# The interpolation of a pair moved two turns ahead of its own, and both residual sums put at one turn

### Which function is being tuned?

```python
x = x + _L0_conv_ref(_gn(x), ...)      # x: (8, 256, 64, 64) f32
x = x + _L1_conv_ref(_gn(x), w_off, b_off, w)

# _modulated_dcn, inside layer 1
v = (samp(y0, x0) * ((1 - ly) * (1 - lx))[:, None] + samp(y0, x0 + 1) * ((1 - ly) * lx)[:, None]
     + samp(y0 + 1, x0) * (ly * (1 - lx))[:, None] + samp(y0 + 1, x0 + 1) * (ly * lx)[:, None])
v = v * mask[:, None]
return jnp.einsum('bckhw,ock->bohw', v, w.reshape(w.shape[0], C, KK))
```

### Which lines change?

For pair m of an image, the order of steps before was: lerp(m), a fill, turn(m-1), the gathers of pair m+4 (numbered by single gathers in the code), scale(m+2), a fill. It becomes: lerp(m+1), two fills, turn(m), the gathers of pair m+5, scale(m+3). So between lerp(m) and turn(m) lie four fills and one other lerp where three fills and one other lerp lay; between scale(m) and lerp(m) lie two fills where three lay; between turn(m-3) and lerp(m) lie two fills where three lay. The second residual sum of a chunk moves one turn earlier, to the turn at which TensorE contracts the second half of the chunk's last tap. No instruction is added or taken away.

```diff
-            steps.append(("lerp", b, m))
+            interpolate(m + 1)
             done = fill(2 * m + 1, done)
-            steps.append(("turn", b, m - 1))
-            if m > 0:
-                steps.append(("gather", b, 2 * (m - 1) + NG, 2 * m + NG))
-            scale(m + 2)
             done = fill(2 * m + 2, done)
-        steps.append(("turn", b, PAIRS - 1))
+            steps.append(("turn", b, m))
+            steps.append(("gather", b, 2 * m + NG, 2 * m + 2 + NG))
+            scale(m + 3)
...
                     if t == 1 and pair == 0 and u > 8:
-                        add_residual(b * NCH + c - 1, 0)
-                    elif t == 1 and pair == 1 and u > 8:
-                        add_residual(b * NCH + c - 1, 1)
+                        for oh in range(2):
+                            add_residual(b * NCH + c - 1, oh)
```

More of the change, by code:

```diff
@@ L354, in scale, with interpolate @@
                 steps.append(("scale", b, m, not offsets_run[0]))
+        def interpolate(m):
+            if m < PAIRS:
+                steps.append(("lerp", b, m))
         steps.append(("gather", b, 0, NG))
@@ L359, in order_of_steps @@
         done = fill(0, done)
+        interpolate(0)
+        scale(2)
         for m in range(PAIRS):
-            steps.append(("lerp", b, m))
+            interpolate(m + 1)
             done = fill(2 * m + 1, done)
-            steps.append(("turn", b, m - 1))
-            if m > 0:
-                steps.append(("gather", b, 2 * (m - 1) + NG, 2 * m + NG))
-            scale(m + 2)
             done = fill(2 * m + 2, done)
-        steps.append(("turn", b, PAIRS - 1))
+            steps.append(("turn", b, m))
+            steps.append(("gather", b, 2 * m + NG, 2 * m + 2 + NG))
+            scale(m + 3)
         steps.append(("conv.end", b))
```

### Where does the old version spend its time?

One profiled execution on the slowest core, in us unless ns is written; L12 is line 12 of the kernel. 1 busy time (PEld: TensorE's weight loads), 2 busy tenths in 40 slices (PEclk: granted clock), 3 DMA queues, 4 the chain that ended last, 5 costly groups with the idle time before them and its releaser, 6 DMA issues. The chain is left out here.

```text
span 5063.1 us, 80271 instructions
## 1 busy us (share of the span) xinstructions
PE 4816.1 (95%) x26864; PEld 2658.8 (53%) x26864; DVE 4324.9 (85%) x11040; ACT 2344.8 (46%) x5584; POOL 2260.6 (45%) x2311
## 2 busy tenths in 40 slices
PE   7889999999999999999999999999999999988999
PEld 4545554555545555455554555545555455544555
DVE  6848888888988889888898888988888988888887
ACT  2244444344443444534444344443444444455766
POOL 0004444444444444444444444444444444446776
PEclk9999999999999999999999999999999999999999
DMA  5447888888788788978889788897878977889999
GB/s 181 150 152 254 277 287 306 298 277 283 267 328 283 267 286 276 334 270 272 285 277 336 259 278 285 282 339 251 287 274 283 336 254 275 272 284 382 382 398 362
DMA packets 490804, 1446.79 MB, mean 286 GB/s; under 512 B 47380, under 2 KB 117404, under 8 KB 490140
## 3 DMA queue, kind: packets, MB, share of 16 engines
q0 software_dynamic: 331776, 1208.11, 67.8%
q1 hardware_dynamic: 158620, 233.55, 13.0%
HBM read 1309.08 MB, written 132.39 MB: 285 GB/s over the span
## 5 line engine op out<-in xcount | busy, mean ns | idle before, releaser
L883 POOL DMA_INDIRECT G<-table,IDX x2304 | 2259.7, 981 | 2763.1 <-DVE V L1566 2027.9
L902 PE MATMUL ps<-VT,s_wconv 128*128 128x512 f32 x4608 | 2253.3, 612 | 45.8 <-DVE R L1343 38.4
L1566 DVE SCALAR_TENSOR_TENSOR V<-G,WT,V 128x256 f32<-128x256 f32 x4320 | 1892.9, 479 | 115.8 <-DVE V L1566 4.1
L1283 ACT ACTIVATE VT<-ps 128x512 f32<-128x512 f32 x1152 | 686.3, 596 | 2206.5 <-PE ps L1122 2181.2
L902 PEld LDWEIGHTS ps<-VT,s_wconv 128*128 128x128 f32 x4608 | 816.9, 192 | 854.6 <-issue 815.3
L1553 DVE SCALAR_TENSOR_TENSOR V<-G,WT 128x256 f32<-128x256 f32 x2304 | 1010.5, 478 | 160.5 <-ACT G L1269 116.4
L1269 ACT ACTIVATE G<-G,WT 128x256 f32<-128x256 f32 x1872 | 851.5, 499 | 62.2 <-DMA G<-table,IDX 61.4
L1122 PEld LDWEIGHTS ps<-s_ident,V 128*128 128x128 f32 x4320 | 539.5, 142 | 646.4 <-issue 643.2
L1303 DVE TENSOR_TENSOR E<-ps,s_band 128x512 f32<-128x512 f32 x1024 | 648.4, 682 | 224.5 <-PE ps L964 143.9
L1122 PE MATMUL ps<-s_ident,V 128*128 128x128 f32 x4320 | 656.3, 275 | 45.7 <-DVE V L1566 44.6
L940 PE MATMUL ps<-XN,s_wqk 128*128 128x512 f32 x1024 | 487.1, 604 | 12.4 <-ACT XN L1182 11.7
(11 more groups left out here) (109 smaller groups left out, 2982.5 us busy)
## 6 DMA issues: line engine op xcount, KB each, us to landing
table<-E SPq DMA_DIRECT2D x256, 256.0 KB, 7.2
G<-table,IDX POOLq DMA_INDIRECT x2304
X<-in_x SPq DMA_DIRECT2D x64, 512.0 KB, 8.5
G<-in_x SPq DMA_DIRECT2D x56, 512.0 KB, 4.3
x<-X SPq DMA_DIRECT2D x56, 512.0 KB, 6.9
R<-x SPq DMA_DIRECT2D x56, 512.0 KB
out<-R SPq DMA_DIRECT2D x56, 512.0 KB, 6.5
out<-X SPq DMA_DIRECT2D x8, 512.0 KB, 7.6
```

The lines of the kernel that those rows point to most:

```text
L883: e.indirect_dma_start(G[a % NG][:, :], None, T[b % 2], bass.IndirectOffsetOnAxis(ap=IDX[:, col:col + 1], axis=0)).then_inc(d_g[a % NG], 16)
L902: mm = e.matmul(CV[oh][:, :], s_wconv[:, h, t, oh * P:(oh + 1) * P], VT[U % 2][:, h, :], start=(t == 0 and h == 0), stop=(t == 8 and h == 1))
L1283: e.activation(VT[U % 2][:, :, 2 * P * pair:2 * P * (pair + 1)], BK[banks.place[use]][:, :].rearrange("p (h n) -> p h n", h=2), ACT.Copy). ...
L1566: e.scalar_tensor_tensor(vt[:, :], gt[:, q * C:(q + 1) * C], WT[:, col, q:q + 1], vt[:, :], ALU.mult, ALU.add).then_inc(lerp[q - 1], 1)
```

### How long did it take before?

| what | before |
|---|---|
| time, median of 3 | 5065.91 us (5062.95 to 5066.83) |
| the profiled execution | 5064.89 us, span 5063.1 us |
| granted TensorE clock, mean | 0.988 |
| TensorE busy | 4816.1 us, 95% |
| VectorE busy | 4324.9 us, 85% |
| ScalarE busy | 2344.8 us, 46% |
| GpSimd busy | 2260.6 us, 45% |
| gather queue's packets | 67.8% of 16 DMA engines |

### Did it help?

The edit cost 1.7% of the run time.

The changed kernel takes 5151.89 us (median of 8 runs, 5148.97 to 5154.37) against 5063.62 us before (8 runs, 5062.95 to 5066.83): a ratio of 1.0173, 95% interval 1.0162 to 1.0184. It is slower by 88 us, where 5032 us, some 32 us less than before, was forecast. The profiled execution has a span of 5146.8 us and a granted clock of 0.982, where it had 5063.1 us and 0.988.

A forecast was written before the change was run, and what follows sets the result against it. TensorE was taken to bound the kernel where the change acts. Steady-stretch terms -25, -10, -12 and +12 gave -35 us, scaled to seven images about -40, less a little returning as other waits: 5032 us, range 4990 to 5085.

The forecast's parts named there:

- TensorE bounds the kernel: From 900 to 4500 us TensorE is busy about 578 of every 600 us, so only its idle time can be won.
- the last image neither gains nor loses: From about 4500 us on, DMA engines are busy 0.98 of the time, and no order of steps helps there.
- The wait for the lerp ahead of the transposes: Steady stretch: TensorE's 29.3 us wait should mostly go, by 25 us, with the lerp half a period further ahead.
- The residual sum's wait: Steady stretch, ahead of a contraction: perhaps a third of TensorE's 30.9 us goes, entered as -10 us.
- Slow matmuls: Matmuls after a TensorE pause run slowly; each long wait avoided is worth about 1.4 us more, -12 us in all.
- The step that failed: Lerp and turn at one place between the fills: waits inside fills for masked products, 12.7 us, may shrink.
- The way to the other side: VectorE, held at each of 56 chunks' second sum, reaches fills late; TensorE loses 1 us net a chunk: 5100 us; slower 0.25.
- The loss of VectorE's lead: VectorE may run ahead of TensorE by less, waiting at sums when it leads: 12 us of new TensorE idle.

### Why was the prediction wrong?

The main cause of the outcome is the place of each turn's contraction, 1.9 us of TensorE's work that waits for nothing in the fills. Between two turns TensorE does two fills (the steps of layer 0 and of the next image's offsets) in either order, but the new order moves the contraction by one fill, to the place where the lerp stands. The fills are chains that go from TensorE to VectorE or ScalarE and back. From its old place the contraction covered the wait for several of these answers; at its new one TensorE stood and waited: the listed waits in the fills grew from 119.5 to 192.7 us in all. With the contraction alone put back at the end of the first fill, and the lerp, the transposes, the eviction, the scaling and both residual sums left where the change had put them, the kernel took 5075.21 us (ratio to before 1.0021), against 5151.89 us for the whole change.

Point by point:

- That TensorE bounds the kernel was right, and so was that the last image neither gains nor loses: from the first to the last eviction of that image it took 387 us before and 388 us after.
- The wait for the lerp ahead of the transposes was forecast to fall by 25 us in the steady stretch, as the lerp stood further ahead. It fell by 2.0, from 29.3 to 27.3 us, in 16 waits instead of 42. The distance in the list grew by one fill, but in the same stretch VectorE was itself held for longer: 159.6 us at scaled rows and 103.1 us at contractions, where it was 70.7 and 53.1 us. That this used up the distance is read from the traces and was not tried.
- The residual sum's wait was forecast to fall by 10 us and fell by 12.6, from 30.9 to 18.3 us. Only this term was of the right size.
- Slow matmuls were forecast to cost 12 us less, at a price of 1.4 us that was read behind a wait of 2.50 us, though the waits for the lerp were at most 1.9 us. TensorE's busy time for the same matmuls grew by 17.4 us, and the mean granted clock fell from 0.988 to 0.982. The contractions took 0.612 us each in both kernels; slower were matmuls of the fills, those to queries and keys (0.604 to 0.613 us) and those of the offsets, which follow the transposes of the padded image (0.600 to 0.623 us).
- The step that failed: "VectorE's lerp and TensorE's turn now also stand at the same place between the fills, so that the waits inside the fills may shrink". It looked at the balance of two long blocks and not at what the contraction had done in its old place, which was to cover the wait for answers within the fills. The waits in the fills grew by 73.2 us where they were to shrink, and with slow matmuls they outweigh what the two other waits lost (16.0 us in the whole run). They grew where the list of steps lost a contraction: ahead of the projections by 39.3 us, ahead of the transposes of the padded image by 24.4 and ahead of the collection of logits by 17.8; the wait ahead of the transposes of the logits, where the list gained contractions, fell by 9.1. The waits ahead of the selection changed by 3.2 us in all.
- The way to the other side was named with the wrong mechanism: VectorE held at the second residual sum. (Its own sum does not give its 5100 us: 1 us net in each of 56 chunks is 5122.) With that sum alone moved, on the old order, VectorE waited longer for contractions (90.1 instead of 60.4 us) but the kernel lost only some 6 us (ratio 1.0012, interval 1.0003 to 1.0022). In the new order it cost some 13 us, since without it that order took 5138.96 us (1.0152), and the order alone some 76.
- The loss of VectorE's lead was given 12 us of TensorE's time. With the scaling put back between the fills the wait for scaled rows fell from 223.4 to 17.5 us and the kernel to 5120.65 us (1.0113), so up to 31 us hang on it or on ScalarE being free sooner behind a turn; the lerp then waited 184.9 us for V buffers. With two more V buffers besides (and the ninth tap contracted with the eighth's weights, to make room) that wait vanished too, and the time stayed at 5119.05 us (1.0105). VectorE's lead is not what the kernel lacked.

The parts do not add up singly: the late scaling costs up to 31 us with the turn behind both fills, and none that can be seen with the whole turn back between them (5068.43 us with the scaling late and the sums joined, against 5068.37 us for the joined sums alone on the old order). How far the late scaling acts through VectorE's wait and how far through ScalarE's next answer to TensorE was not tried apart; that TensorE's wait for XN fell from 36.5 to 25.4 us speaks for the second. Which chain in the fills loses most was read from the traces and not tried. One more thing stays open. In every kernel that was run the lerps stood at the same places among the steps of layer 0, so the runs do not tell whether the contraction must stand between particular steps of layer 0 or must stand away from VectorE's lerp.

### What carries over to other kernels?

On the engine that bounds the time, look at what a block of independent work covers: here it was worth most between a step that asks another engine for something and the step that needs the answer. Before moving such a block to ease its own wait, count the pairs of steps that it stands between, before and after, and add up their waits: here the waits of the pairs were 83.0 us and those in the fills 119.5 us, and the change eased the first at the price of the second. A wait on an engine that is not the bound (184.9 us here) can be taken away whole with no gain; a run that removes it is the test.

### What was not expected of the hardware?

A pause of TensorE of 2.95 us was followed by two groups of four matmuls at 2.47 and 3.13 us in place of about 1.9 us each, so that it cost 1.8 us more (2.47 + 3.13 - 2 x 1.9). The mean granted clock of the profiled runs goes with this: 0.988, 0.990, 0.991 and 0.992 in the kernels with the contraction away from the lerp (before, with only the sums joined, with the turn back, with the contraction back) and 0.982 and 0.983 in those with it beside the lerp (the whole change and the new order alone, and with the scaling alone back).
